# Ten of 25 target tiles summed from fetched rows, with row lists in five runs of two tiles

## What was changed

Target tiles with a stored relational adjacency go from 16 to 15 (30 halves), tiles summed from fetched rows from nine to ten (40 parts). The row lists, three runs of three tiles before, become five runs of two tiles, so two more blocks of the edge list are fetched, transposed and decoded; the arrays and matmuls that find a run's beginning are sized by tiles in a run (`EACH`). The order of parts and halves follows from the new numbers; the last tile's plain adjacency goes to the other buffer, and one array of rows is made smaller.

```diff
-DENSE = 16
+DENSE = 15
 HALVES = 2 * DENSE
 FEW = 32
 BLOCKS, CAP = 9, 10
 SPARSE = NT - DENSE
 GATHERED = SPARSE * PARTS_OF
-RUNS = 3
-RUN = SPARSE // RUNS * PARTS_OF * CAP
+RUNS = 5
+EACH = SPARSE // RUNS
+RUN = EACH * PARTS_OF * CAP
...
-                for j in range(RUNS):
+                for j in range(EACH):
                     c = DENSE + j
-                    e.matmul(at, row_sel[:, j, :], g.ends1[:, c + 1:c + 1 + 2 * RUNS + 1:RUNS], start=j == 0, stop=False)
-                    e.matmul(at, row_cor[:, j, :], g.ends1[:, c:c + 2 * RUNS + 1:RUNS], start=False, stop=False)
+                    e.matmul(at, row_sel[:, j, :], g.ends1[:, c + 1:c + 1 + EACH * (RUNS - 1) + 1:EACH], start=j == 0, stop=False)
+                    e.matmul(at, row_cor[:, j, :], g.ends1[:, c:c + EACH * (RUNS - 1) + 1:EACH], start=False, stop=False)
...
     def home(m):
-        return 2 if DENSE <= m < NT - 1 else m % 2
+        return 2 if DENSE <= m < NT - 1 else min(m, DENSE) % 2
...
-    upto = [max(0, min(GATHERED - 1, (m - 1) * GATHERED * 2 // 61)) for m in range(HALVES)] + [GATHERED]
+    upto = [max(0, min(GATHERED - 1, (m - 1) * GATHERED * 2 // (2 * HALVES - 3))) for m in range(HALVES)] + [GATHERED]
     after = [range(upto[m - 1] if m else 0, upto[m]) for m in range(HALVES + 1)]
...
-        g.rows = g.sb("rows", [P, 4, D])
+        g.rows = g.sb("rows", [P, 2, D])
```

More of the change, by code:

```diff
@@ L177, in prepare @@
     begin, cnt, blk, t1, t2 = (g.small[:, c, :] for c in range(5))
-    row_sel, row_cor = (g.arena[:, 5184 + k * RUNS * RUN:5184 + (k + 1) * RUNS * RUN].rearrange("p (j c) -> p j c", j=RUNS)
+    row_sel, row_cor = (g.arena[:, 5184 + k * EACH * RUN:5184 + (k + 1) * EACH * RUN].rearrange("p (j c) -> p j c", j=EACH)
                         for k in range(2))
@@ L539, in begins @@
                          stop=True)
-                e.wait_ge(s_rsel, 5 + 2 * RUNS)
+                e.wait_ge(s_rsel, 5 + 2 * EACH)
                 e.wait_ge(s_rcode, 1)
```

## The computation

```python
def _rel_conv(h, W, loop_w, b, src, dst, etype, relu):
    h_rel = jnp.einsum('ni,rio->rno', h, W)          # 8 relations
    msg = h_rel[etype, src]
    agg = jax.ops.segment_sum(msg, dst, num_segments=h.shape[0])
    out = agg + h @ loop_w + b
    return jax.nn.relu(out) if relu else out
h = _rel_conv(feats, W1, loop_w1, b1, src, dst, etype, relu=True)
h = _rel_conv(h, W2, loop_w2, b2, src, dst, etype, relu=False)
```

## Baseline

| what | value |
|---|---|
| time, median of 3 runs (lowest, highest) | 2590.44 us (2585.18, 2592.6) |
| the profiled execution's own time, and its span | 2599.84 us, 2598.0 us |
| PE, DVE, ACT, POOL busy in the span | 1958.7, 1321.7, 675.0, 1478.0 us |
| 600 to 900 us (building): PE, DVE, ACT, POOL busy | 155.0, 204.7, 151.0, 229.0 us |
| the same stretch: granted TensorE clock | 0.60 |
| 1600 to 1700 us (relational layers): PE, DVE, ACT, POOL busy | 99.7, 28.2, 2.6, 65.7 us |
| the same stretch: granted TensorE clock | 1.00 |
| chain that ended last, by engine | PE 49%, DVE 2%, issue 1% |
| its largest lines | L1868 26%, L1267 12%, L1848 6%, L1824 4% |

### Profiler output for the unedited kernel

How to read it: one execution, slowest core, us unless ns; L and a number is a source line. 1 busy time by engine, 2 the same in 40 slices (tenths; PEclk the granted TensorE clock), 3 DMA queues, 4 the chain that set the end, 5 groups by cost and what they waited for, 6 DMA issues and landing times.

```text
span 2598.0 us, 33454 instructions
## 1 busy us (share of the span) xinstructions
PE 1958.7 (75%) x11712; PEld 1074.8 (41%) x11712; DVE 1321.7 (51%) x3185; ACT 675.0 (26%) x1332; POOL 1478.0 (57%) x1529
## 2 busy tenths in 40 slices
PE   6844544455544445444999999999999999999996
PEld 2411111111111111122655555555555555577775
DVE  6466666666666666654332222222233333367765
ACT  3344544454544444524300000000000010110000
POOL 5277777777777777762056666674666666500000
PEclk8956556665666656666999999999999999999998
DMA  5545555555555555555264544445444444410000
GB/s 171 196 120 156 165 163 159 162 169 170 167 171 163 165 159 165 161 183 199 97 219 149 175 153 151 149 153 172 146 153 150 140 167 147 143 41 1 1 6 21
DMA packets 183329, 370.17 MB, mean 142 GB/s; under 512 B 38760, under 2 KB 119254, under 8 KB 174838
## 3 DMA queue, kind: packets, MB, share of 16 engines
q1 hardware_dynamic: 129208, 263.74, 28.8%
q0 software_dynamic: 48704, 101.21, 14.7%
q10 hardware_dynamic: 5246, 3.03, 0.4%
HBM read 232.54 MB, written 135.28 MB: 142 GB/s over the span
## 4 chain that ended last, share of the span: by engine, by line
PE 49%; DVE 2%; issue 1%; ACT 0%; DMA 0%; SPq 0%; ACTq 0%
PE ps_out L1868 26%; PE ps_out L1267 12%; PE ps_out L1848 6%; PE ps_out L1824 4%; PE ps_t L1308 1%; DMA bias<-in_L_gnn_ln_b 0%; PE ps_t L1798 0%; DVE arena L1613 0%; PE ps_out L1838 0%; ACT CS L1325 0%; DVE H L1468 0%; DVE CS L1463 0%; DVE CS L1459 0%; DVE CS L1462 0%; DVE CS L1458 0%
## 5 line engine op out<-in xcount | busy, mean ns | idle before, releaser
L927 POOL DMA_INDIRECT arena<-table_rel,key_rel x784 | 778.0, 992 | 277.8 <-issue 235.3
L1578 POOL DMA_INDIRECT arena<-table_cut,src_at x324 | 311.3, 961 | 267.2 <-DMA table_cut<-Z 113.1
L1042 PE MATMUL ps_t<-arena 128*128 128x50 f16 x1568 | 96.3, 213 | 475.0 <-DVE arena L955 474.9
L945 DVE SCALAR_TENSOR_TENSOR arena<-arena,keep_max 128x128 f32<-128x128 f32 x784 | 274.8, 351 | 336.6 <-DMA arena<-table_rel,key_rel 324.9
L1578 POOL DMA_INDIRECT arena<-table_next,src_at x324 | 313.6, 968 | 179.8 <-issue 91.4
L1099 ACT ACTIVATE arena<-ps_out 128x800 fp8e4<-128x800 f32 x512 | 400.1, 835 | 46.2 <-PE ps_out L1055 46.2
L1055 PE MATMUL ps_out<-arena 128*128 128x400 f16 x1024 | 379.4, 509 | 41.6 <-ACT arena L1099 41.3
L1868 PE MATMUL ps_out<-arena,Z 128*128 128x512 fp8e4 x1600 | 351.4, 380 | 0.9 <-DVE Z L847 0.9
L1868 PE MATMUL ps_out<-arena,cut 128*128 128x512 fp8e4 x1600 | 351.2, 380 | 0.0
L1042 PEld LDWEIGHTS ps_t<-arena 128*128 128x128 f16 x1568 | 79.3, 116 | 555.6 <-DVE arena L955 535.4
L961 DVE TENSOR_TENSOR arena<-iota,arena 128x1072 f16<-128x1072 f16 (+1 forms) x384 | 271.3, 706 | 0.0
(11 more groups left out here) (312 smaller groups left out, 2020.9 us busy)
## 6 DMA issues: line engine op xcount, KB each, us to landing
arena<-adjacency SPq DMA_DIRECT2D x64, 1600.0 KB, 7.2
adjacency<-arena SPq DMA_DIRECT2D x160, 320.0 KB
running_rows<-arena SPq DMA_DIRECT2D x392, 128.0 KB
arena<-adjacency_plain SPq DMA_DIRECT2D x50, 400.0 KB, 7.0
table_rel<-arena SPq DMA_DIRECT2D x25, 512.0 KB, 2.7
arena<-table_rel,key_rel POOLq DMA_INDIRECT x784, 2.9
adjacency_plain<-adj SPq DMA_DIRECT2D x50, 128.0 KB, 2.5
arena<-table_cut,src_at POOLq DMA_INDIRECT x324
```

Of the source, the lines that this page charges most:

```text
L927: e.indirect_dma_start(message(t), None, table, bass.IndirectOffsetOnAxis(key[:, t:t + 1], 0)).then_inc(s_msg[t % both], 16)
L945: e.scalar_tensor_tensor(fold(t), fold(t - 1), g.keep_max[:, t:t + 1], message(t), ALU.add, ALU.max).then_inc(s_run, 1)
L1042: e.matmul(out[:, :, w * WIN:(w + 1) * WIN], g.hot_low[:, q % 2, w // 2, :, w % 2], g.hot_flat[:, q % 2, w // 2, :, w % 2].rearrange("p (a ...
L1578: e.indirect_dma_start(g.picked[:, w % 2 * BLOCKS + k, :, :].rearrange("p a f -> p (a f)"), None, tables[y], bass.IndirectOffsetOnAxis(g.s ...
```

## Measured

New time over old: 1.0218, so slower.

| | before | after |
|---|---|---|
| time, median of 8 runs (lowest, highest) | 2590.51 us (2585.18, 2592.6) | 2646.45 us (2640.69, 2651.32) |
| ratio to before, 95% interval | | 1.0218 (1.0206 to 1.0231) |
| the profiled execution, and its span | 2599.84, 2598.0 us | 2644.14, 2642.4 us |
| first fetch of the building stage starts at | 133.3 us | 133.3 us |
| first to last matmul of the fetched parts, start to start | 1329.2 to 2270.8 us | 1323.0 to 2314.8 us |

The kernel is 56 us slower. The last row holds most of the loss: from their first fetched part to their last, the two relational layers take 991.8 us instead of 941.6 us, 50 us more. (The profiled execution of before was 9 us above its median, so the two spans differ by less than the medians.)

The account below looks back on a forecast made before the run. PE was taken to set the two relational layers' length, POOL's fetches the building stage's. From 2590 us, 26 us less PE work, 30 us more waits and 5 us for row lists gave 2599 us, likely between 2576 and 2620.

Parts of the forecast that it names:

- PE's own work: On PE over both relational layers: 44 us of dense halves removed, 18 us of fetched parts added, 26 us less.
- POOL's slack: POOL's waits for PE, 62 and 75 us in the two layers; four more parts and shorter layers use nearly all.
- the size of the waits: PE's idle time before fetched parts in the relational layers: 16 us before, 46 us after, 30 us more.
- The pairs and the crowd at the layer's end: Relational layers: with two buffers a pair's second part waits, the last three parts come together; in the 30 us more.
- The row lists, put at 5 us: Before the building stage: two more lists, each a 3.0 us chain on DVE; with shorter lists, 5 us more.
- the building stage's fetches: POOL's 784 row fetches set the building stage's pace, one every 1.27 us or so, their number unchanged.
- the faster rival: Relational layers: rows land early, 26 us kept but for 6; 2574 us; over 0.3% faster has chance 0.23.

## Looking back

### Why the prediction was wrong

The kernel became 56 us slower (2646 us against 2590), where 2599 us, likely between 2576 and 2620, had been forecast. The main cause is that PE runs dry before fetched parts. After 11 of a layer's 30 dense halves two parts now follow one another (after 5 of 32 before), only two parts are buffered, and the second of a pair, and the last part of a layer, are due before their rows are there. PE's idle time before parts went from 16.2 to 73.4 us over both layers, and 14 of the 19 parts behind such waits ran slower. That two buffers and the order of the parts cause the loss is shown: with a third buffer, and nothing else, the ten-tile kernel took 2555.9 us, 1.1% less than the kernel before; with the same two buffers and the parts spread evenly it took 2567.8 us; with six fetches for a part instead of nine (three blocks of its rows left out), 2553.5 us.

- PE's own work, forecast as 44 us removed and 18 us added: close. The dense halves fell by 43.4 us over both layers (1600 + 1600 matmuls of 0.22 us to 1500 + 1500). The parts without waits would add 14 us: with six fetches for a part, where few waits are left, they took 177.0 us against 162.8 us before the change.
- POOL's slack, forecast as nearly all gone: half right. POOL waited 137 us for PE before the change and still 95 us after it, so its total was not the limit. But there is little left once PE's waits go: POOL waited 14 us with even parts and 3.2 us with a third buffer.
- The failed step is the size of the waits: PE's idle time before parts was put at "46 us after, 30 us more" than the 16 us before. It measured 73.4 us, 57 us more. The pairs and the crowd at the layer's end were named, and only their price was too low: the last part alone cost 8.9 us in the first layer and 8.5 us in the second, and most pairs 2 to 5 us each.
- What that price left out is how late rows can land: a part was priced at its nine fetches on POOL, 11.2 us, with nothing from the last fetch to the arrival of the rows. A load of 1.6 MB for a later half starts when a dense half ends, just when the second part's rows are due. In 13 of the 19 waits (39.1 us) the last fetch had left POOL before PE fell idle, and the part started 3.5 to 6.2 us after it; in 12 of these waits the DMA engines were 55 to 94% busy, in the thirteenth only the last 0.3 us were a wait. At the two layers' ends, with the DMA engines 20 and 21% busy, it was 1.5 and 1.6 us. Had the rows always landed in 1.6 us, with the fetches where they are, some 35 of the 73.4 us would be left, an estimate from these waits. No run moved the loads, so this share is read from the trace and not shown by a run. The Trainium skill, DMA: Bandwidth & Descriptors, section "Issuing engines are not separate DMA queues", says that transfers started by different engines share the same 16 engines and interleave; the trace agrees, as far as these waits show it.
- A term was missing from the sum: after a wait PE is slower as well. In 14 of 19 cases the part behind it took 2.9 to 4.0 us instead of 2.2. The granted clock was 0.50 of full speed behind the 8.9 us wait, the 1.2 GHz level of its two, and 0.56 on average behind the wait at 1387 us. Over both layers that is about 18.5 us (195.5 us of parts against 177.0 us with six fetches for a part). The Trainium skill, TensorE: Matmul & The Clock Gate, section "Part 1: The HAM clock gate", says that the default state is throttled and activity releases it; the trace agrees, with 0.50 behind the 8.9 us wait and 1.00 again from 1799 us on.
- The row lists, put at 5 us: not seen. The chain of five lists took 13.3 us instead of 9.1 (2.66 us each instead of 3.0), but began at 118.0 instead of 122.2 us, and the building stage's first fetch came at 133.3 us in both profiles. All four profiled kernels with five lists begin them between 116.2 and 118.0 us, both with three lists at 122.2 us. Why the tile products ahead of them ran earlier was not tried.
- Two small slips changed nothing: the building stage's fetches come every 1.30 us (784 of them start within 1015.4 us) and not every 1.27, and the terms of the faster rival add up to 2575 and not 2574 us.

From PE's rows: -43.4 us of halves, +32.7 us of parts with their slow running (162.8 to 195.5), +57.2 us of waits give +46.5 us; the stretch from the first to the last part grew by 50 us in the profiles. The projections of the tiles, 2 us slower behind the waits, are part of the rest. The medians differ by 56 us; the last 6 us are not placed, as the profiled execution of the kernel before was itself 9 us above its median.

### What to carry to other kernels

When work is moved from a full engine to a feeding engine, count not only the feeder's total but the shortest time that any item gets, from the release of its buffer to its use. Set against it the item's fetches and the time its rows take to land while other loads run: here 11.2 us, and 1.5 to 6.2 us. Where the consumer took two items in a row, two buffers were too few, and either a third buffer or an even order mended it. A consumer that runs dry in many short waits pays again where its clock falls, so price both. If the moved work is to pay, look first at whether the old kernel already waits: the third buffer alone was worth 21 us to nine tiles (2586.0 to 2565.3 us), and with it the tenth tile brought 9 us more (2555.9 us), where with two buffers and the old kind of order it had cost 56 us.

### What the runs showed of the hardware that was not expected

What a wait did to the clock did not go by its length: in the changed kernel one of 2.4 us was followed by a part of 3.6 us, two of 3.2 and 3.4 us by parts of 2.2 us; in the kernel before, one of 2.0 us was followed by a part of 3.8 us. The rows of the same kind of fetch were there 1.5 to 1.6 us after it had left POOL with the DMA engines 20% busy, and up to 6.2 us after it beside a load of 1.6 MB. Of the 19 waits before parts, the profile named DVE's codes for nine, though six fetches instead of nine, with the codes untouched, took nearly all of them away.
